# One load and one split of the input in place of four loads and sixteen splits

**Trace summary.** How to read it: one execution, slowest core, us unless ns; L and a number is a source line. 1 busy time by engine, 2 the same in 40 slices (tenths; PEclk the granted TensorE clock), 3 DMA queues, 4 the chain that set the end, 5 groups by cost and what they waited for, 6 DMA issues and landing times.

```text
span 7820.9 us, 55594 instructions; the slowest of 8 cores (7798.6 to 7820.9 us)
## 1 busy us (share of the span) xinstructions
PE 5123.4 (66%) x17593; PEld 1894.2 (24%) x17938; DVE 2873.1 (37%) x4790; ACT 1125.3 (14%) x2132; POOL 0.2 (0%) x4
## 2 busy tenths in 40 slices
PE   1677767767776537665624887778777755574664
PEld 0222222222222213322311222222222222232231
DVE  2545545545543222323232443343433422222232
ACT  0212202202212001110100221122211200110010
POOL 0000000000000000000000000000000000000000
PEclk9788888888888768887867988898888877787887
DMA  4324314324321224554452000000000122455444
GB/s 100 108 58 98 92 53 108 79 64 112 75 53 49 67 70 143 153 167 147 143 164 51 11 15 15 17 11 17 15 17 10 33 61 65 119 159 165 148 144 145
DMA packets 781277, 649.72 MB, mean 83 GB/s; under 512 B 516544, under 2 KB 713408, under 8 KB 764608
## 3 DMA queue, kind: packets, MB, share of 16 engines
q1 hardware_dynamic: 780992, 646.15, 29.5%
HBM read 469.89 MB, written 75.50 MB: 70 GB/s over the span
## 4 chain that ended last, share of the span: by engine, by line
PE 52%; DVE 19%; DMA 16%; issue 7%; ACT 4%; SPq 1%; DVEq 0%; ACTq 0%
PE bank L160 52%; DMA wdsb<-wdT_sc 4%; DVE rls L209 3%; ACT abuf L171 3%; DMA otl_b<-otl_sc 2%; DVE stat L204 2%; DMA XT_hi<-xhi 1%; DMA XqT<-xqtm 1%; DMA XT_lo<-xlo 1%; DMA hqT<-hq 1%; DVE khp L198 1%; DVE klp L193 1%; DVE khl L198 1%; DMA z<-y_sc 1%; DMA wusb<-wuT_sc 1%
## 5 line engine op out<-in xcount | busy, mean ns | idle before, releaser
L171 ACT ACTIVATE abuf<-bank,negC 128x512 f32<-128x512 f32 (+3 forms) x1664 | 831.4, 600 | 3277.4 <-DVE bank L188 2465.6
L160 PE MATMUL bank<-abuf,vp 128*65 128x512 f32 x2560 | 1256.6, 650 | 0.0
L160 PE MATMUL bank<-XT_hi,apwh 128*128 128x512 bf16 x1444 | 480.1, 487 | 832.5 <-DVE apwl L193 342.8
L160 PE MATMUL bank<-wdsb,hqT 128*128 128x512 bf16 x2008 | 501.1, 407 | 575.8 <-DMA wdsb<-wdT_sc 572.8
L209 DVE RECIPROCAL rls<-bank 1x512 f32<-1x512 f32 x128 | 429.5, 3355 | 716.0 <-PE bank L160 715.6
L160 PE MATMUL bank<-wgsb,XqT 128*128 128x512 bf16 x2010 | 495.3, 388 | 297.9 <-DMA wgsb<-wgT_sc 293.9
L160 PE MATMUL bank<-klp,khl 128*128 128x512 bf16 x1184 | 468.9, 396 | 323.0 <-ACT abuf L171 315.4
L160 PEld LDWEIGHTS bank<-abuf,vp 128*65 128x65 f32 x2560 | 376.3, 151 | 844.1 <-issue 843.5
L160 PE MATMUL bank<-qlo,khp 128*128 128x512 bf16 x1280 | 512.2, 400 | 27.3 <-DVE vp L198 19.8
L160 PE MATMUL bank<-wusb,XqT 128*128 128x512 bf16 x2004 | 492.9, 387 | 35.7 <-DVE htsb L188 30.9
L188 DVE TENSOR_TENSOR htsb<-bank,gts 128x512 f32<-128x512 f32 x256 | 177.1, 692 | 822.6 <-PE bank L160 822.6
(11 more groups left out here) (84 smaller groups left out, 3356.5 us busy)
## 6 DMA issues: line engine op xcount, KB each, us to landing
wdsb<-wdT_sc SPq DMA_DIRECT2D x128, 1024.0 KB, 5.3
wgsb<-wgT_sc SPq DMA_DIRECT2D x64, 1024.0 KB, 7.6
wusb<-wuT_sc SPq DMA_DIRECT2D x64, 1024.0 KB, 10.0
pw<-Wg SPq DMA_DIRECT2D x64, 512.0 KB, 4.5
pw<-Wu SPq DMA_DIRECT2D x64, 512.0 KB, 4.6
pw<-Wd SPq DMA_DIRECT2D x64, 512.0 KB, 5.0
x_tm<-x SPq DMA_DIRECT2D x8, 2048.0 KB, 18.5
xrd<-x SPq DMA_DIRECT2D x32, 512.0 KB, 4.9
```

Source lines behind the costliest of these rows:

```text
L160: e.matmul(o, l, r, start=a, stop=b),
L171: e.activation(o, i, f, bias=b, scale=s, accum_out=a),
```

**Timings so far.**

- time, median of 4 runs: 7841.11 us (7809.72, 7829.78, 7852.44, 8159.14)
- the profiled execution: 7822.37 us, span of its slowest core 7820.9 us
- spans of the 8 cores: 7798.6 to 7820.9 us
- PE busy: 5123.4 us (66%)
- DVE busy: 2873.1 us (37%)
- granted TensorE clock, mean of the cores: 0.826 to 0.830 of full speed
- TensorE clock in 40 slices, tenths: 9788888888888768887867988898888877787887
- load of x, 8 transfers of 2048 KB: median 18.5 us from issue to landing
- transposes of xhi and xlo, 32 each: 3.1 and 3.0 us from issue to landing

**Computes.**

```python
# x: (16, 2048, 1024) f32
q, k, v = x @ Wq, x @ Wk, x @ Wv            # split into 16 heads of 64
scores = q @ k.T / 8 + (-50) * causal
out = softmax(scores) @ v
x = layernorm(x + out @ Wr)
gate = silu(bitlinear(x, w_gate)); up = bitlinear(x, w_up)     # inner size 4096
x = layernorm(x + bitlinear(gate * up, w_down))
```

**Modification.** x of a sequence is loaded by one transfer of 8192 KB in place of four of 2048 KB. One cast makes the whole of xhi (128 x 16384) and one subtraction the whole of xlo, in place of sixteen of each on 1024 columns. The first transpose of xhi waits for the whole cast, the first of xlo for the whole subtraction; their order (hi, lo, hi, lo, ...), number and size stay. The first projections wait for the last transpose of each part, where the first half of a projection waited for the first eight of each.

```diff
--- before.py
+++ after.py
@@ -428,26 +428,21 @@
                 x_tm = _es1.enter_context(self.sbg("x_tm", [128, c.TC * D], F32, side="right")).ap()
                 xhi = _es1.enter_context(self.sbg("xhi", [128, c.TC * D], BF16)).ap()
                 xlo = _es1.enter_context(self.sbg("xlo", [128, c.TC * D], BF16)).ap()
-                xr = x_tm.rearrange("p (tc d) -> p tc d", tc=c.TC)
-                sr = self.x_in[s].rearrange("(tc p) d -> p tc d", p=128)
-                nx = max(1, c.TC // 4)
-                t_x4 = [self.dma(xr[:, 4 * i:4 * i + 4], sr[:, 4 * i:4 * i + 4])
-                        for i in range(nx)]
+                t_x = self.dma(x_tm.rearrange("p (tc d) -> p tc d", tc=c.TC),
+                               self.x_in[s].rearrange("(tc p) d -> p tc d", p=128))
+                t_hi = self.copy(xhi, x_tm, waits=[t_x])
+                t_lo = self.stt(xlo, x_tm, 1.0, xhi, ALU.mult, ALU.subtract,
+                                waits=[t_hi])
                 t_Xh_l, t_Xl_l = [], []
                 for tc in range(c.TC):
-                    dsl = slice(tc * D, (tc + 1) * D)
-                    th = self.copy(xhi[:, dsl], x_tm[:, dsl],
-                                   waits=[t_x4[tc // 4]])
-                    tl = self.stt(xlo[:, dsl], x_tm[:, dsl], 1.0, xhi[:, dsl],
-                                  ALU.mult, ALU.subtract, waits=[th])
                     t_Xh_l.append(self.dmat(
                         XT_hi.rearrange("p (dh tcc tl) -> p tcc dh tl",
                                         dh=DC, tcc=c.TC)[:, tc],
-                        xhi[:, dsl], waits=[th]))
+                        xhi[:, tc * D:(tc + 1) * D], waits=[t_hi]))
                     t_Xl_l.append(self.dmat(
                         XT_lo.rearrange("p (dh tcc tl) -> p tcc dh tl",
                                         dh=DC, tcc=c.TC)[:, tc],
-                        xlo[:, dsl], waits=[tl]))
+                        xlo[:, tc * D:(tc + 1) * D], waits=[t_lo]))
             self.t_XT_parts = (t_Xh_l, t_Xl_l)
 
             wstage = _es0.enter_context(
@@ -478,8 +473,7 @@
 
     def t_XT_for(self, qp):
         h, l = self.t_XT_parts
-        n = min(len(h), 8 * qp + 8)
-        return h[:n] + l[:n]
+        return [h[-1], l[-1]]
 
     def prefetch_w(self, pair, wstage):
         c = self.c
```

**Effect.** In some executions of every kernel here the cores of one die, or of both, had a lower granted clock and the time was some per cent longer, as on die 0 (0.787, against 0.830 on die 1) in the profiled execution of the changed kernel; times and differences below leave those executions out, and that kernel's rows are of core 4, on die 1.

The account below looks back on a forecast made before the run. At each sequence's head, with TensorE idle, one chain of transfers was taken to set the time. Delays of 22.3 and 22.5 us gave 7841 + 45 = 7886 us, range 7850 to 7920.

Parts of the forecast that it names:

- the loss of early chunks: Head of each sequence: the first transpose already waits for the last load, at 32.2 us, so losing early splits delays nothing.
- the finer waits of the first projection: First projection: its weights load after the last transpose, so finer waits gain nothing and losing them costs nothing.
- the cast at 8.6 us: VectorE, each sequence's head: one whole cast before the second transpose, 16 x 0.53 + 0.16 = 8.6 us.
- the subtraction at 17.1 us: VectorE, each sequence's head: one whole subtraction before the second transpose, 32 x 0.53 + 0.16 = 17.1 us.
- the second transpose by 22.3 and 22.5 us: First and second sequence heads: the second transpose starts later by these amounts, and the thirty behind it shift too.
- +45 us: Both sequence heads: summed delay of 22.3 and 22.5 us; +55 us if no fixed part were saved.
- the strongest way to no slowdown: Attention stages: 22 us more TensorE rest before each returns as higher clock, leaving about 7841 us; no separate chance given.
- The start, 7841 us: Whole kernel: the time before the change, to which the forecast added 45 us.
- its chance of 0.64: Whole kernel: chance given to slower; within 0.5% had 0.34, faster by over 0.5% had 0.02.

**Why the prediction was right.**

The cause is the split of x in one cast and one subtraction: it puts 8.7 + 17.2 us of VectorE between the landed load and the second transpose, at the head of each sequence, while TensorE rests. With the sixteen small splits put back into the changed kernel, single load and coarse waits kept, it took 7834.76 us, and the two heads (from the start, or from the issue of the load, to the first matmul of the q projection) were within 0.8 us of the kernel before, against +42.2 us with the whole split.

- The prediction said that the first transpose already waits for the whole load, so that the loss of early chunks costs nothing. Right to about 1 us a head. With the split by chunk but a single load, the heads stayed at +0.8 us; with four loads but the split whole, they stayed at +42.9 us. The early split was work done in time that was not short; without it the second transpose came 1.1 and 0.9 us later behind the load. In every kernel here a transpose also waits for the plain loads issued before it. The Trainium skill, "DMA: Bandwidth & Descriptors", Rules for kernel authors, says that a transpose next to ordinary transfers needs no such wait, only one from another stream of transposes; no run here shows it, as none took that wait away.
- It said that the finer waits of the first projection gain nothing, as its weights are loaded behind the last transpose. Right, and the coarse waits even saved 0.6 us a head: from the split of the first weights to the first matmul it was 1.0 us with waits on eight transfer semaphores, and 0.36 us with two.
- It put the cast at 8.6 us and the subtraction at 17.1 us. Measured: 8.69 and 17.22 us. The fixed part of an instruction, from one of 16,384 columns against sixteen of 1024, is (16 x 1.226 - 17.225) / 15 = 0.159 us for the subtraction and (16 x 0.686 - 8.694) / 15 = 0.152 us for the cast. The Trainium skill, "VectorE: DVE Perf Modes", The TRN2 errata, gives a measured fixed term of about 150 cycles at 0.96 GHz, and says that one large tile pays it once and many small ones each time; the trace agrees, with 153 and 146 cycles. Saving it fifteen times over made VectorE's work 4.7 us shorter, and the kernel slower.
- It moved the second transpose by 22.3 and 22.5 us and let all behind it follow: +45 us. As medians of the eight cores the second transpose moved by 22.8 and 23.3 us; at the first matmul 20.7 and 21.5 us of it were left, +42 in all. So the shift does not quite pass through whole. About 1 us a head is in the transposes, which from the start of the second to the landing of the last took 96.8 and 96.5 us in place of 97.7 and 97.5; why is not shown. Another 0.6 us a head is the saving by the coarse waits. The other 0.5 us, in the first head, is in the load and split of the first weights, which took 5.9 to 9.2 us there in either kernel.
- As the strongest way to no slowdown it named a higher granted clock given back for the longer rest. That did not happen: with the split done five times over, 251 us more rest at the heads, core 0 had the same granted clock (0.82 and 0.84) in the other stretches, and their length changed by 3 us at most; on no core was the clock higher. Of the first slices of the kernel before, only the very first stands at 9 tenths, and TensorE rests in 143.5 of its 195.5 us.

The start, 7841 us, was about 16 us high: the mean of the kernel before is 7825.4 us. With it the same +45 us gives 7870 us, against 7867.2 measured. That the change came out above 0.5% (39 us), where the prediction put its chance of 0.64, is partly luck: 0.53% was measured, and its interval, 0.30% to 0.77%, lies on both sides.

**What to carry to other kernels.**

Count a merged instruction by when its first consumer can start, not by what the engine saves: sixteen small splits cost VectorE 4.7 us more than one and were free here, as each chunk took 1.9 us and its two transposes 6.2. Where a whole-tile operation can't be avoided, the order of its consumers decides how much is seen: with the transposes that need only the first result put first, 17 us of VectorE work left the chain without getting shorter. Before giving an early load credit for overlap, look for what its consumer waits for besides it; here a fence over all transfers had already taken that overlap away.

**What the runs showed of the hardware that was not expected.**

Longer rest of TensorE left its clock where it was, or a little lower, and cost nothing that can be told from the spread at the restart. The granted clock in the second head is 0.50, the lower of its two levels (1.2 GHz), with TensorE at rest; the first matmuls behind it still run slowly and the next at full pace. PE's timeline behind the second head (start us, us, operation, idle before), the kernel before, core 0 and then core 3:

```profile
4170.90 5.32 PE L160 MATMUL bank<-XT_hi,apwh 128*128 128x512 bf16 x16 [152.29 <-DMA wstage<-Wv]
4176.06 3.62 PE L160 MATMUL bank<-XT_lo,apwh 128*128 128x512 bf16 x16
4176.65 6.37 PE L160 MATMUL bank<-XT_hi,apwh 128*128 128x512 bf16 x16 [152.76 <-DMA wstage<-Wv]
```

The same with the split done five times, core 0 and then core 1:

```profile
4426.77 6.51 PE L160 MATMUL bank<-XT_hi,apwh 128*128 128x512 bf16 x16 [281.79 <-DVE apwl L193]
4433.12 3.62 PE L160 MATMUL bank<-XT_lo,apwh 128*128 128x512 bf16 x16
4418.91 5.76 PE L160 MATMUL bank<-XT_hi,apwh 128*128 128x512 bf16 x16 [280.48 <-DVE apwl L193]
```

On core 0 the first sixteen matmuls took 1.2 us longer after 282 us of rest in place of 152, and the sixteen behind them the same 3.62 us. But that is the spread between cores, not the longer rest: where the view shows the sixteen as one row, they took 4.9 to 6.4 us before and 5.8 to 6.5 us with the split done five times, and behind the first head 5.3 to 6.5 and 4.9 to 6.5 us. The 1.00 that the view gives for the first head does not tell the speed there: on core 0 of the kernel before the first sixteen matmuls behind it took 5.40 us, as slow as behind the 0.50 of the second.

Each semaphore that the first matmul waits for costs time even when its transfer landed long ago. From the end of the weights' split to the first matmul it was 1.00 us with waits on eight transfer semaphores, 0.36 us with two, and 0.25 us with one (all transposes of xhi first, where the two waits fall on the same semaphore). That is about 0.11 us for each, an estimate from (1.00 - 0.36) / 6 and 0.36 - 0.25. That the waits are the cause is worked out from these three values and the order in the program, where they stand behind the wait for the split; no run changed them alone.
